# Six late weight loads move from SyncE's DMA queue to ScalarE's

**Trace summary.** The page is one execution under the profiler, slowest core; times in us unless marked ns, Lnnn a source line. Parts: engine busy times, 40 slices in busy tenths (PEclk is TensorE's granted clock), DMA queues, the critical chain, the costliest instruction groups (busy, mean ns, idle before and its releaser), DMA issues.

```text
span 401.1 us, 5970 instructions; the slowest of 8 cores (394.6 to 401.1 us)
## 1 busy us (share of the span) xinstructions
PE 351.3 (88%) x2000; PEld 182.9 (46%) x2000; DVE 300.7 (75%) x575; ACT 223.9 (56%) x343; POOL 120.7 (30%) x93
## 2 busy tenths in 40 slices
PE   1999576877699899999999949999999999999994
PEld 1465132223255435443545736454454445445473
DVE  3689899999998998899667963556655875645863
ACT  3675735434479575757757612564644545464941
POOL 0058069455314311111111532211216412121173
PEclk9999889889999989999999978999999999999999
DMA  7968996301011053110026965010214102002031
GB/s 198 307 238 139 120 322 216 101 26 26 26 30 53 1 132 78 29 26 29 3 76 115 129 159 104 2 27 28 53 26 97 37 26 53 28 8 85 18 106 52
DMA packets 19965, 33.38 MB, mean 83 GB/s; under 512 B 2720, under 2 KB 12064, under 8 KB 19040
## 3 DMA queue, kind: packets, MB, share of 16 engines
q1 hardware_dynamic: 19936, 33.01, 34.0%
HBM read 29.72 MB, written 3.28 MB: 82 GB/s over the span
## 4 chain that ended last, share of the span: by engine, by line
issue 59%; POOL 18%; DVE 8%; DMA 5%; PE 5%; SPq 2%; ACT 1%; POOLq 0%; DVEq 0%
POOL hl L1397 8%; POOL v_sb L1390 3%; DMA kt<-qk_rows 3%; POOL qk_st L1409 3%; PE wk L1437 2%; DMA id<-ident 2%; SPq L420 2%; POOL sq_u L1409 1%; DVE x_sb L561 1%; POOL sq_a L1409 1%; DVE ring L694 1%; DVE hf L713 1%; PE acc L1624 1%; DVE slots L820 1%; DVE vn_a L604 1%
## 5 line engine op out<-in xcount | busy, mean ns | idle before, releaser
L694 DVE TENSOR_TENSOR ring<-ring 128x1024 f32<-128x1024 f32 x64 | 81.5, 1275 | 47.5 <-ACT ring L1211 47.2
L1397 POOL TENSOR_TENSOR hl<-hf,hh 128x512 f16<-128x512 f32 x36 | 43.7, 1213 | 218.1 <-ACT hh L1227 218.1
L1543 PE MATMUL av<-ring,v_sb 128*64 128x512 f32 x256 | 65.6, 630 | 10.8 <-DVE ring L694 10.7
L1211 ACT ACTIVATE ring<-sim_pair 128x1024 f32<-128x1024 f32 x64 | 65.1, 1018 | 15.6 <-PE sim_pair L1524 11.5
L1437 PE MATMUL wk<-xh,slots 128*128 128x512 f16 x260 | 68.9, 388 | 4.7 <-DVE slots L820 3.8
L1227 ACT ACTIVATE hh<-hf 128x512 f16<-128x512 f32 x36 | 22.6, 628 | 67.3 <-DVE hf L713 67.3
L1567 PE MATMUL acc<-slots,hh 128*128 128x256 f16 x144 | 39.2, 272 | 3.1 <-POOL hl L1397 2.3
L1437 PEld LDWEIGHTS wk<-xh,slots 128*128 128x128 f16 x260 | 23.0, 99 | 38.4 <-issue 16.9
L1437 PE MATMUL wk<-xl,slots 128*128 128x512 f16 x130 | 39.3, 384 | 0.0
L1569 PE MATMUL acc<-slots,hl 128*128 128x256 f16 x144 | 39.2, 272 | 0.0
L1568 PE MATMUL acc<-slots,hh 128*128 128x256 f16 x144 | 39.2, 272 | 0.0
(11 more groups left out here) (275 smaller groups left out, 653.5 us busy)
## 6 DMA issues: line engine op xcount, KB each, us to landing
comb<-comb_rows SPq DMA_DIRECT2D x32, 256.0 KB, 3.9
slots<-w_exp SPq DMA_DIRECT2D x6, 1152.0 KB, 15.8
comb<-head_rows SPq DMA_DIRECT2D x32, 128.0 KB, 3.0
raw_wa<-wa SPq DMA_DIRECT2D x2, 1024.0 KB, 15.6
qt<-qk_rows SPq DMA_DIRECT2D x16, 128.0 KB, 5.3
kt<-qk_rows SPq DMA_DIRECT2D x16, 128.0 KB, 9.0
qk_rows<-qk_st SPq DMA_DIRECT2D x6, 256.0 KB, 2.9
x_sb<-x SPq DMA_DIRECT2D x2, 512.0 KB, 10.9
```

Source lines behind the costliest of these rows:

```text
L694: tt(tiles, tiles, tiles, ALU.mult).then_inc(square_done, 2)
L1211: a(ring[:, 2 * s % NR_:2 * s % NR_ + 2, :], sim_pair[s % 2][:, :, :], ACT.Relu).then_inc(relu_done, 2)
L1397: tt(hl[:, n % 2, :], hf[:, n % 2, :], hh[:, n % 2, :], ALU.subtract).then_inc(h_lo, 1)
L1543: ins = mm(av[64 * half:64 * half + 64, :], v_sb[:, j, h * DV:(h + 1) * DV], ring[:, (2 * s + half) % NR_, :], start=(j == 0), stop=(j == ...
```

**Timings so far.**

- time, median of 3 runs: 405.09 us (404.67 to 406.23)
- the profiled execution: 402.84 us, span of the slowest core 401.1 us
- spans of the eight cores: 394.6 to 401.1 us
- TensorE matmul busy: 351.3 us (88%)
- VectorE busy: 300.7 us (75%)
- ScalarE busy: 223.9 us (56%)
- GpSimd busy: 120.7 us (30%)
- HBM read, written: 29.72 MB, 3.28 MB

**Computes.**

```python
xn = layernorm(x)                                   # x: 16 x 512 x 256, f32
# attention, 16 heads, keys of 16, values of 64
q, g = split(xn @ Wqg); k, v = split(xn @ Wkv)
q, k, v = l2norm(q), l2norm(k), l2norm(v)
aggr = relu(q @ k.T) ** 2 @ v
attn = (tanh_norm(aggr) * tanh(silu(g))) @ Wout
# experts: 16 routed (top 4 of 2 of 4 groups) and 2 shared, inner width 128
s = sigmoid(xn @ router.T); combine = 2.5 * normalised scores of the chosen four
ffn = sum_e combine[:, e] * down_e(silu(gate_e(xn)) * up_e(xn)) + shared(xn)
out = x + attn + ffn
```

**Modification.** ScalarE issues the last four of the six expert loads, the gates' weights and the output weights, in the set-up of the first sequence, after its copies of the first tokens and before it reads the first keys' and queries' bank. SyncE issues two expert loads, then the four writes of keys and queries, the sixteen reads, and the second sequence's tokens. The bytes and the semaphores stay the same.

```diff
-FIRST_LOADS = 4
+FIRST_LOADS = 2
...
             load_qk(0, True)
             load_qk(0, False)
-            load_experts(FIRST_LOADS)
             load_x(1)
-            for n in range(FIRST_LOADS + 1, EA // LOAD):
-                load_experts(n)
-            load_wa(GATE)
-            sp.dma_start(raw_wo, w_out).then_inc(wo_loaded, 16)
             keep_combine(0)
...
+            def load_late():
+                for n in range(FIRST_LOADS, EA // LOAD):
+                    nc.scalar.dma_start(raw_exp[:, LOAD * n:LOAD * n + LOAD, :],
+                                        w_exp[:, LOAD * n:LOAD * n + LOAD, :]).then_inc(exp_loaded[n], 16)
+                nc.scalar.dma_start(raw_wa[:, :, sections[GATE]],
+                                    wa[:, sections[GATE]].rearrange("(m p) n -> p m n", p=P)).then_inc(
+                    wa_loaded[GATE], 16)
+                nc.scalar.dma_start(raw_wo, w_out).then_inc(wo_loaded, 16)
...
             first_tokens()
+            load_late()
             upper_qk(0, 0, first_banks[0])
             high_wa(VAL)
```

**Forecast.** Bound by set-up: ScalarE and VectorE prepare weights, first scores wait for engine-limited reads. Scores 6 to 7 us later, less 2.1 us VectorE slack, leaves 4 to 5 us, a little less at the end: 409 us, range 404 to 413.5 us.

**After the run.** The kernel now needs 2.7% more time.

| | before | after |
|---|---|---|
| time, median | 405.66 us (first 3 runs: 405.09) | 415.69 us |
| the profiled execution | 402.84 us | 414.86 us |
| span of the slowest core | 401.1 us | 413.1 us |
| spans of the eight cores | 394.6 to 401.1 us | 410.5 to 413.1 us |
| PE, DVE, ACT busy | 351.3, 300.7, 223.9 us | 351.5, 300.5, 223.7 us |

Some executions, such as the fourth before the change at 421.74 us, fall in a slower state; every ratio here is of fast runs alone, and each median, though taken over all runs, lies within 0.6 us of the median of the fast ones. The ratio of after to before is 1.027, with a 95% interval of 1.020 to 1.034: the change made the kernel 10.6 us slower (415.69 against 405.09 us). PE, DVE and ACT have no more work than before, so the added time is waiting.

A forecast was written before the change was run, and what follows sets the result against it.

The forecast's parts named there:

- The large loads compete with the reads: Set-up, DMA engines: 4.4 MB of loads, 12 us, go ahead of or beside the reads; 6 us of it competes.
- the strongest way named to the other side: Reads slow for another reason than engine time, loads beside them free, ScalarE's issues hidden: about 404 us; no separate chance.
- The keys land near 58.5 us: Reads of keys in the set-up: kt lands near 58.5 us instead of 52.4, after idle engine time takes 6 us.
- The writes move by about 1 us: Set-up: about 1 us of ScalarE's issue time is left over and moves the writes of keys and queries as well.
- ScalarE's issues are mostly hidden: ScalarE in the set-up: six issues take 3 to 4 us, mostly hidden by a 2.26 us wait; about 1 us left.
- VectorE has 2.1 us of slack and the rest is carried to the end: VectorE at the first scores: 2.1 us of slack, the remaining 4 to 5 us mostly carried to the end.

**Why the forecast had the direction and missed the size.**

The forecast was 409 us, with 404 to 413.5 us as the range, and the kernel took 415.69 us against 405.09 us. The main cause: the change puts two expert loads, the gates' and the output weights, 4.46 MB in all, ahead of the writes and reads of keys and queries on the same sixteen DMA engines. The first scores wait for those reads. On the slowest cores of the profiled executions they started at 64.2 us instead of 52.4 us, and the time rose by 10.6 us.

**The large loads compete with the reads: right.** With those four transfers alone put back behind the reads, and the other two loads left on ScalarE, the kernel took 405.12 us against 404.49 us before. With the four issued only after the writes had landed, beside the reads, it took 415.74 us. So the strongest way named to the other side, that large loads run beside the reads for nothing, did not hold. The Trainium skill, "DMA: Bandwidth & Descriptors", section "Issuing engines are not separate DMA queues", says that transfers run on the same 16 DMA engines and interleave, whichever engine started them; the runs agree, since the kernel took 414.54 us with all of them in SyncE's queue and 415.69 us with six in ScalarE's.

**The keys land near 58.5 us: this term failed.** The forecast took 12 us of engine time for the loads ahead of the reads, took off 6 us of idle DMA time that they would fill, and so had the last keys land 6 us late. The scores in fact moved by 11.8 us between the slowest cores, and by 12.8 us between the medians of the eight. These are the engines' shares in the kernel before, from the windows view. The columns are the stretch, its length, busy time and instructions of PE, PEld, DVE, ACT and POOL, then the granted clock, the DMA share and GB/s:

```profile
24.00:26.00 2.00, 2.00 (x16) 1.38 (x15) 1.72 (x2) 2.00 (x4) 0.00 (x0) 1.00 0.82 318
26.00:28.00 2.00, 1.94 (x16) 1.59 (x16) 1.93 (x4) 2.00 (x6) 1.96 (x1) 1.00 0.17 61
28.00:30.00 2.00, 2.00 (x16) 1.40 (x14) 2.00 (x2) 1.98 (x5) 2.00 (x3) 1.00 0.38 121
30.00:32.00 2.00, 2.00 (x15) 1.47 (x14) 2.00 (x3) 1.99 (x5) 2.00 (x2) 1.00 0.68 228
32.00:34.00 2.00, 2.00 (x16) 1.41 (x14) 1.93 (x5) 1.81 (x4) 1.92 (x3) 1.00 0.17 58
34.00:36.00 2.00, 2.00 (x11) 0.75 (x10) 1.86 (x3) 0.98 (x3) 1.86 (x2) 1.00 0.99 170
```

Between 26 and 34 us the engines were idle for 2 x (0.83 + 0.62 + 0.32 + 0.83) = 5.2 us. Of that, 1.7 us lie between 32 and 34 us: the hand-over, from the end of the last write's data to the first data of the reads. Loads that are served ahead of the writes don't fill it, they only move it, because the reads wait for the writes. After the change it is there again, later:

```profile
18.00:20.00 2.00, 2.00 (x7) 0.39 (x4) 0.42 (x3) 0.90 (x2) 0.00 (x0) 1.00 0.74 171
20.00:22.00 2.00, 2.00 (x8) 0.63 (x6) 1.14 (x2) 0.00 (x0) 0.00 (x0) 1.00 0.83 286
...
42.00:44.00 2.00, 0.00 (x0) 0.00 (x0) 2.00 (x14) 2.00 (x5) 0.00 (x0) 1.00 0.81 297
44.00:46.00 2.00, 0.42 (x2) 0.17 (x3) 2.00 (x5) 0.83 (x2) 0.00 (x0) 0.81 0.03 9
46.00:48.00 2.00, 2.00 (x6) 0.72 (x5) 1.93 (x12) 1.62 (x4) 0.00 (x0) 0.50 0.96 170
```

So 3.5 us were to be had, not 6: this is the term that was most mis-sized. The loads cost 4.46 MB at 332 GB/s, the rate of the set-up loads before the change, which is 13.4 us, not 12. That gives 52.4 + 13.4 - 3.5 = 62.3 us. The measured 64.2 us holds 0.8 us more for the hole at 18 to 22 us (shares of 0.74 and 0.83 where the kernel before had 1.05 and 0.94), when SyncE's two loads were running out and ScalarE's just began. About 1.1 us is left unassigned. The same sum comes near the other runs: 62.3 us against 63.2 us measured with everything in one queue, where there is no such hole, and 52.4 + 13.4 = 65.8 us against 65.3 us measured with the loads beside the reads, where they used none of the idle time. This sum was made after the result and compares slowest cores, which differ from run to run. By the medians of the eight cores it leaves more open: 2.1 us of the 12.8 us after the change, 1.7 us with one queue, and almost nothing with the loads beside the reads.

**The writes move by about 1 us: right for their issue, wrong for their landing, but not what set the size.** The last write was issued 0.6 us later (1.5 us between the medians of the eight cores), but it landed 12 us later, at 45.0 us, since the loads were served in between. It looks like the cause, and it is only the form that the loss took: with the writes landing in 2.44 us as before, and the loads beside the reads instead, the scores started at 65.3 us.

**ScalarE's issues are mostly hidden: right.** They took 3.25 us of ScalarE's time, and some 0.7 us of it, a median over the cores, was left after the wait of 1.2 to 2.3 us that the next copy used to have.

**VectorE has 2.1 us of slack and the rest is carried to the end: right at the first square, too much at the end.** VectorE's first square of the scores came 9.8 us later for scores that came 11.8 us later, so 2.0 us were absorbed there. To the end little of that survived: on the two slowest cores 348.7 and 348.9 us follow the first scores. The table takes the medians of the eight cores in each profiled execution.

| kernel | first scores, us | span, us | from there to the end, us |
|---|---|---|---|
| before | 50.65 | 399.45 | 348.8 |
| after | 63.45 | 411.05 | 347.6 |
| two loads alone on ScalarE | 51.45 | 399.75 | 348.3 |
| everything on SyncE, loads first | 62.25 | 409.8 | 347.6 |
| before, with the reads held back | 61.05 | 410.15 | 349.1 |
| last four loads beside the reads | 64.2 | 410.85 | 346.7 |

Whatever delays the first scores, 347 to 349 us follow. Holding the reads back with no load in front delayed the scores by 10.4 us and made the kernel 9.9 us slower (414.42 against 404.49 us); it also held back the fifth expert load, for which GpSimd waited 6.2 us, but only 349.1 us follow its first scores, against 347.6 us after the change. The change delayed them by 12.8 us and cost 10.6 us. So the late scores account for the loss, and nothing else that the change does costs anything to speak of. The forecast took off 2.1 us and "a little" more for slack; by the medians 1.2 us was there.

In sum, the forecast rise of 4 us came out as 10.6 us because the delay of the reads was priced at 6 us instead of 12 to 13, and because more slack was taken off than reached the end.

**What to carry to other kernels.**

Moving a load to another engine's queue doesn't give it another DMA engine: price it by its bytes at the rate of its neighbours, and add that to every small transfer that comes after it and that somebody waits for. When idle DMA time is counted as room for loads ahead of a write, leave out the hand-over from that write to the read that depends on it. A load that nobody waits for belongs behind the transfers that set the start of the next stage: the fifth and sixth expert load, issued behind the reads at about 41 us, held up no engine in the kernel before, while the first scores waited for the keys.

**What the runs showed of the hardware.**

With work in both queues the DMA engines served about as many packets of the one as of the other, though they differed in size by a factor of six. The DMA view of the kernel after from 33 to 37 us, with queue, packets, MB, and share of 16 engines:

```profile
q10 hardware_dynamic: 179, 1.07, 85.1%
q1 hardware_dynamic: 179, 0.17, 12.0%
```

Queue q10 is ScalarE's (loads, 6 kB a packet in the mean), q1 SyncE's (writes, 1 kB). From 37 to 41 us the counts were 254 and 251. The same count of packets left the writes 12% of the engines' time from 33 to 37 us, and each of the four took 13.1 to 14.2 us to land instead of 2.3 to 6.0 us. The Trainium skill, "DMA: Bandwidth & Descriptors", section "Queues, rings and completion order", says that each engine goes round robin between the queues and switches only at the end of a packet; the equal counts agree with taking turns.

Issuing was held up as well. With the large loads beside the reads, SyncE's eight issues of `kt` (the reads of the keys) took 10.70 us instead of 3.7 us. ScalarE showed no such hold-up after the change: its six issues took 4.3 us from the first's start to the last's end. The runs don't show what sets the difference.
